# Negated maxima handled per group of four heads, and both halves of a cross-attention group's keys weighed in one step

### Which function is being tuned?

```python
scores = jnp.einsum('bhqd,bhkd->bhqk', qh, kh) / jnp.sqrt(jnp.float32(dh))   # H = 16, dh = 8
attn = jax.nn.softmax(scores, axis=-1)
o = jnp.einsum('bhqk,bhkd->bhqd', attn, vh)
```

### Which lines change?

`neg_split`, `turn_max` and `place` run once for each group instead of once for each unit; in a cross-attention each then handles both halves of the queries (four transposes instead of two, 512 elements a partition in `place` instead of 256). `weigh` runs once for each group, over both `probs_t` slots; the wait of `exp_tile` for a free slot refers to the group's weighing. The ring has 16 entries fewer. The lists of issue order of all five engines are new. Matmuls of `score`, `score_t` and `weigh` and the transposes are the same in number and shape.

```diff
+GROUP_END = {n: i for i, n in enumerate(n for n, (u, b, g, p) in enumerate(UNITS) if p == T_KEYS[u] // TQ - 1)}
+GROUP_OF = [i for i, n in enumerate(GROUP_END) for _ in range(T_KEYS[UNITS[n][0]] // TQ)]
+END_OF = [n for n in GROUP_END for _ in range(T_KEYS[UNITS[n][0]] // TQ)]
-        + [("turn_max", n) for n in ((t - UNIT - 2) // UNIT,) if t % UNIT == 2 and t > UNIT and n not in AT_ONCE]
+        + [("turn_max", n) for n in ((t - UNIT - 2) // UNIT,) if t % UNIT == 2 and t > UNIT and n in GROUP_END and n not in AT_ONCE]
...
             def neg_split(n):
+                i = GROUP_END[n]
+                neg, less, zero = [tile.rearrange("p (q s e) -> p q s e", q=QT, e=2)
+                                   for tile in (neg_max[:, i % 2, :], neg_rest[:, i % 2, :], zeros[:, :])]
...
             def exp_tile(n):
                 if n % UNIT == 0 and n // UNIT >= 3:
-                    act.wait_ge(weighted, n // UNIT - 2)
+                    act.wait_ge(weighted, GROUP_OF[n // UNIT - 3] + 1)
...
             def place(n):
-                rows = q_stack[u][:, b % 2, 2 * g:2 * g + 2, q]
+                rows = q_stack[u][:, b % 2, 2 * g:2 * g + 2, :]
...
             def weigh(n):
                 pe.wait_ge(exped, UNIT * (n + 1))
...
-                for t in range(2):
-                    kt = 2 * p + t
+                for kt in range(kts):
+                    slot, t = (n - p + kt // 2) % 3, kt % 2
                     for j in range(GROUP):
                         at = V_STEP * (GROUP * g + j)
                         last = mm(ps[32 * j:32 * j + V_WIDTH, 4, 0:TQ], v_ones[u][:, b % 2, kt, at:at + V_WIDTH],
-                                  probs_t[:, n % 3, j, t, :], start=kt == 0, stop=kt == kts - 1,
+                                  probs_t[:, slot, j, t, :], start=kt == 0, stop=kt == kts - 1,
                                   tile_position=(0, 32 * j))
...
             def turn_max(n):
-                qts = range(QT) if u == "self" else [p]
                 for s in range(2):
-                    for a, qt in enumerate(qts):
-                        at = (s * len(qts) + a) * P
-                        last = nc.tensor.transpose(out[:, at:at + P], neg_part[:, n % 2, qt, s, :], ident16[:, :])
+                    for qt in range(QT):
+                        at = (s * QT + qt) * P
+                        last = nc.tensor.transpose(out[:, at:at + P], neg_part[:, group % 2, qt, s, :], ident16[:, :])
```

More of the change, by code:

```diff
@@ L161 @@
 STREAM = [x for ring in RING for x in ([("score", ring[1], i) for i in range(products(ring[1]))] if ring[0] == "max" else [])
-          + [ring] + ([("neg", ring[1] // UNIT)] if ring[0] == "max" and ring[1] % UNIT == UNIT - 1 else [])]
+          + [ring] + ([("neg", ring[1] // UNIT)] if ring[0] == "max" and ring[1] % UNIT == UNIT - 1 and ring[1] // UNIT in GROUP_END else [])]
 EXPS = [x for n in range(TILES) for x in (("score_t", n, 0), ("score_t", n, 1), ("exp", n))]
 WEIGHTED = [x for n, (u, b, g, p) in enumerate(UNITS)
-            for x in [("weigh", n)] + ([("heads", n), ("turn", n), ("norm", n)] if p == T_KEYS[u] // TQ - 1 else [])]
+            for x in ([("weigh", n)] if p == T_KEYS[u] // TQ - 1 else []) + ([("heads", n), ("turn", n), ("norm", n)] if p == T_KEYS[u] // TQ - 1 else [])]
 GROUP_NO = {n: i for i, n in enumerate(n for kind, n in WEIGHTED if kind == "turn")}
@@ L213 @@
     "SP": (
-        "CCDCCGGDGDDGDDDDCDDDDDDGGGCCCGDDDDDDDCCGCDCCCCCCCCCCCCLYLZG"
+        "CCCCGDGDGCDGDDDDDDDDDDDGCCCGGGDDDDDDDGCCDCCCCCCCGCCCCCCLLYZ"
     ),
     "POOL": (
-        "GCADAAADAAGACAADAAACAAAAAAAAAAAAAACAACAAAAAAACAAACAAAAAAAAAA"
+        "GCADAAADAAACADGAAAAACAAAAAACACAAAAACAACAAAAA"
     ),
     "ACT": (
-        "CCGGCGCGDCCGDGDGDDCDEEEEGEEWEEDGWEEEEGWEEEEDWGDGCDCEEGEECDEECWEGEGEEWEEEEEWEGWCGCGCEEGEEGEEEECEEGEEW"
-        "GEEEEEEGEWEGEEEEEGEWEEDGEEEEGEEWEEEEWECEEECWEECEEWEECGEEWCEEEECELECEECEEWELCEEELECEWELELEEELECEEWEEE"
@@ L222 @@
-        "EEELEEWEELEWCEEECEEWCEEEECEWECEEWCEEEELCEECLCWEELEECELLELECELEEEWEEELEELWEEEEEEEEELWEELEEEECLEEECWEE"
-        "CEEEECEEWEECLEELEEWEELEEEEEELWLCYYCCYCYCYLYZLZYYZLZLZZLLZZLYYLLYYZYYZYZZZZYZYZZ"
+        "CCGGCGCGDCCGDCGDGDDEDEGEEEEWEEDGWEEEEWEEEEGWDGDCGDECEEECGEECEWEGDGEEWEEEEWEEWGCGCGCEGEEEGEEEEGEEECEW"
+        "GEEEEEEGEEEEWGEEEGEEEWGEEEEEGWEEDEWEECEEECEWEECEEWEEGCWEECEEEEECLECEECEEWLCEEEELEECEWELEELEEEELCWEEE"
+        "EEEEELWEELECEEWEECECEWEECWEEECWEECEEEELECECLWCEECLEELEELLEECLEEEEWEEELELEWEEEEEEEELEWELEEECEELEECEWE"
@@ L224 @@
+        "CEELEELECEWEEELECEEEEWEEEEEELWLCYYCCYCCYYLYZLZYYZLZLZZLLZZLYYLLYYZYYZYZZZZYZYZZ"
     ),
     "DVE": (
[L226 to L229, removed]
@@ L230 @@
-        "LZZZZZLLYYZYZYYZZLYZZ"
+        "CCGCGGGDDAAADAAAAAAAADDAAAAAWAAAWCADAAWAGAAWAAAGDAADAAACCAAGAACAWADAWAAAAAWAAAWAAAAGCACAACAAAAGAAAAA"
+        "AAAAAAWAAAAAAAAAGAWCAAAAAAGAAWAAAAWAAAAAACAWAAAAWAACCAWAAAAWAACAAAAAACAACCALAAAWACALALALAAAACAAAWAAA"
+        "AWALAAAAALAAWAALAACAALWAALCCAALWAAAAALWAACAAAACLAAWALCALALLLAAACACAAAAWACALAAAAAAAAAWLAALAALAAWLAALA"
+        "ALAAAAAWAAALACALAALACACAAWAAAAAAWLCWLWLYLCLYCCYLYLLCLYLLZLYLZYZZYYYYZYZZLZZYYZYYZYLZLZZZLZZLYYZYYZYL"
+        "ZZYZZ"
     ),
@@ L232 @@
     "PE": (
[L233 to L242, removed]
@@ L243 @@
-        "YZZLYZYZZ"
+        "KKKKKKKKKCKCKGKKKKGKKCKGKKKKKKKDCGKKKKKGDKKGAAAAGDAAAAGAADAAAAKAKDAKAEAEEAEDAAEGAAEEEAKDEAEAAEAEWAEA"
+        "EAEEAWGAWEAEAEEWEEEEGAWEEEAAEWAEAEEAEDAAAWAAGWDAAAACGDACEAAEAEAEGCAEAEAEEACADEAEAAEAEWCAEAEEAEAGAWAA"
+        "GEEEEWAEEWAEEDEEAEAEWAEEEAEWGAAWAWAACGACGACCAEEEAGEAEEGAEEAEEEAEACAEEEEAGEAEAEEWAEEEAEGEAAEEAWEAEEAE"
+        "EGEAEAEEWAEEEAEGEAEAEAEAEAEAAEEAWAAEEEGAEAAAEEWEAAEAGEAEAWEAAEAEEAAEAEGAEAAEWAEAEAEAEWGAEAEEAWAAEAEE"
+        "CAEEEEACAWEAECEAEWAEEAEEWCEEAEAEWEAEAEEWCAWEAEAEECEEEEAAWCEAEAEELCAEEEEALACEAEEEACCEEAEEAWAALWEAECEA"
@@ new lines @@
+        "EALEAEEECEEEEAWAEEAEELLEAEAAEEWAEEAAEEALACEAEAAEAEWEEAEAAEAWEEAEELAEEAAEEALEAAEAEAELAWEAEAAEAEWLEAEA"
+        "AEAECWAEAEACAEEEAEWCLEAECAWEAEAEELWEAEEAECEAEWAALWEEACAWCEAEAEECEAEEAELEEAEAEWEECEEALACAWCEACEEAECLA"
+        "EEEEALWLEAEEAECAELEEAEALEAEEAELWAEEEAELEAEEAEEAEEAEWAALEEAAWAEEAEELEAEWEAELAEEALEEAEAELLEAEEAEWEAEEA"
+        "ELWEAELAEEACEEAEECEEAAWAEECAEEEELCAEAEEEWLEAEEEACEAEEAEWEAEAEELEAEEECEWEEEACEEEEWEEEELWEEEELEEEELWWL"
+        "CYYCYLCYCLCYLCLYCYLZYZZYLYLZYYZLZYZYZLZYZLZLZYLZLZYZYLYYZLYZZYZZYZYZYZLZYZYZZ"
@@ L578, in _ @@
             pool.wait_ge(neg_set, 2)
[L580 to L590, removed]
-            def neg_split(n):
-                neg, less, zero = neg_in(neg_max, n), neg_in(neg_rest, n), neg_in(zeros, n)
-                parts = [neg_at(n, j) for j in range(3)]
+            def neg_split(n):
+                i = GROUP_END[n]
+                neg, less, zero = [tile.rearrange("p (q s e) -> p q s e", q=QT, e=2)
+                                   for tile in (neg_max[:, i % 2, :], neg_rest[:, i % 2, :], zeros[:, :])]
+                rows = neg_part[:, i % 2, :, :, :].rearrange("p q s (e r) -> p q s e r", r=HALF)
+                parts = [rows[:, :, :, :, NEG_AT + STEP * j] for j in range(3)]
                 pool.wait_ge(ring_done, RING_AT["max", UNIT * n + UNIT - 1] + 1)
-                if n >= 2:
-                    pool.wait_ge(ring_made, RING_AT["turn_max", n - 2] + 1)
+                if i >= 2:
+                    pool.wait_ge(ring_made, RING_AT["turn_max", list(GROUP_END)[i - 2]] + 1)
                 nc.gpsimd.tensor_tensor(parts[0], neg, zero, ALU.add).then_inc(neg_parted, 1)
-                pool.wait_ge(neg_parted, 4 * n + 1)
+                pool.wait_ge(neg_parted, 4 * i + 1)
                 nc.gpsimd.tensor_tensor(less, neg, parts[0], ALU.subtract).then_inc(neg_parted, 1)
-                pool.wait_ge(neg_parted, 4 * n + 2)
+                pool.wait_ge(neg_parted, 4 * i + 2)
                 nc.gpsimd.tensor_tensor(parts[1], less, zero, ALU.add).then_inc(neg_parted, 1)
-                pool.wait_ge(neg_parted, 4 * n + 3)
+                pool.wait_ge(neg_parted, 4 * i + 3)
                 nc.gpsimd.tensor_tensor(parts[2], less, parts[1], ALU.subtract).then_inc(neg_parted, 1)
@@ L672, in v @@
                 if b >= 2:
-                    act.wait_ge(weighted, END_UNIT[u, b - 2])
+                    act.wait_ge(weighted, GROUPS * (SEG[u, b - 2] + 1))
                 act.wait_ge(v_made[c], V_NO[u, b] + 1)
@@ L682, in keep_heads @@
                 i = GROUP_NO[n]
-                act.wait_ge(weighted, n + 1)
+                act.wait_ge(weighted, i + 1)
                 if i >= 2:
@@ L843, in place @@
             def place(n):
-                u, b, g, qt = UNITS[n]
+                u, b, g, _ = UNITS[n]
                 i = RING_AT["turn_max", n]
                 turned_neg = ps[:, i % 2, :].bitcast(bf16)
-                q = slice(0, TQ) if u == "self" else slice(qt * P, qt * P + P)
-                width = q.stop - q.start
-                rows = q_stack[u][:, b % 2, 2 * g:2 * g + 2, q]
-                if n == 0:
```

(39 more changed lines are left out.)

### What did one profiled run look like?

The page is one execution under the profiler, slowest core; times in us unless marked ns, Lnnn a source line. Parts: engine busy times, 40 slices in busy tenths (PEclk is TensorE's granted clock), DMA queues, the critical chain, the costliest instruction groups (busy, mean ns, idle before and its releaser), DMA issues.

```text
span 321.9 us, 6715 instructions
## 1 busy us (share of the span) xinstructions
PE 306.7 (95%) x2440; PEld 179.7 (56%) x2440; DVE 242.9 (75%) x501; ACT 225.1 (70%) x489; POOL 65.9 (20%) x225
## 2 busy tenths in 40 slices
PE   8889999879899999999999999999999999999996
PEld 4555455534444555555556455455555766757684
DVE  5468889769898987998897997999951647557534
ACT  3447867728778586897964886858778568569680
POOL 9024315132222122323121413221120000000000
PEclk9999999999999999999999999999999999999999
DMA  5355335185300000031000401000000000000001
GB/s 148 80 134 131 109 91 130 36 273 104 92 2 9 3 0 2 8 92 51 2 3 2 106 2 49 2 16 2 4 0 2 0 0 2 0 2 1 0 3 49
DMA packets 17025, 14.02 MB, mean 44 GB/s; under 512 B 1888, under 2 KB 16096, under 8 KB 16864
## 3 DMA queue, kind: packets, MB, share of 16 engines
q1 hardware_dynamic: 15984, 13.06, 15.0%
q10 hardware_dynamic: 1008, 0.52, 0.6%
HBM read 4.92 MB, written 0.52 MB: 17 GB/s over the span
## 4 chain that ended last, share of the span: by engine, by line
PE 76%; DVE 12%; ACT 5%; DMA 2%; issue 2%; ACTq 1%; POOL 0%; DVEq 0%; POOLq 0%
PE ps L1116 13%; PE ps L1076 8%; PE ps L1097 8%; DVE neg_max L871 6%; PE ps L1294 4%; PE ps L1286 4%; PE ps L1272 4%; PE ps L1303 3%; PE ps L1004 3%; PE ps L1236 3%; PE ps L1173 3%; PE ps L1133 2%; PE ps L997 2%; PE ps L1180 2%; PE ps L1256 2%
## 5 line engine op out<-in xcount | busy, mean ns | idle before, releaser
L871 DVE TENSOR_REDUCE neg_max<-ps 128x1 f32<-128x512 f32 (+1 forms) x192 | 125.5, 685 | 18.2 <-PE ps L1097 17.5
L694 ACT ACTIVATE probs_t<-ps 128x512 f32<-128x512 f32 x192 | 106.6, 598 | 32.9 <-PE ps L1076 31.7
L1097 PE MATMUL ps<-k_stack_cross,q_stack_cross 64*128 64x512 bf16 x128 | 41.0, 383 | 0.9 <-issue 0.5
L1076 PE MATMUL ps<-q_stack_cross,k_stack_cross 64*128 64x256 bf16 x256 | 40.6, 273 | 0.2
L600 POOL TENSOR_TENSOR neg_part<-neg_max,zeros 128x4 bf16<-128x4 f32 (+1 forms) x48 | 10.6, 221 | 140.7 <-DVE neg_max L871 140.7
L1116 PE MATMUL ps<-probs_t,v_ones_cross 128*32 128x256 f32 x512 | 34.2, 385 | 0.4 <-DVE heads L883 0.2
L1076 PEld LDWEIGHTS ps<-q_stack_cross,k_stack_cross 64*128 64x128 bf16 x256 | 14.8, 94 | 17.0 <-issue 5.7
L1097 PE MATMUL ps<-k_stack_self,q_stack_self 64*128 64x256 bf16 x128 | 21.0, 273 | 0.6 <-DVE neg_max L871 0.2
L1116 PEld LDWEIGHTS ps<-probs_t,v_ones_cross 128*32 128x32 f32 x512 | 13.7, 109 | 13.3 <-issue 5.0
L919 DVE TENSOR_REDUCE b_neg<-ps 128x1 f32<-128x512 f32 (+1 forms) x24 | 15.4, 685 | 7.1 <-PE ps L1236 7.1
L1076 PE MATMUL ps<-q_stack_self,k_stack_self 64*128 64x256 bf16 x128 | 19.6, 273 | 0.4
(11 more groups left out here) (201 smaller groups left out, 589.4 us busy)
## 6 DMA issues: line engine op xcount, KB each, us to landing
k_stack_cross<-part_pc SPq DMA_DIRECT2D x24, 128.0 KB, 2.4
weights<-w_all SPq DMA_DIRECT2D x1, 1920.0 KB, 9.8
q_stack_self<-part_ps SPq DMA_DIRECT2D x24, 64.0 KB, 2.3
q_stack_cross<-part_qs SPq DMA_DIRECT2D x24, 64.0 KB, 2.0
k_stack_self<-part_ps SPq DMA_DIRECT2D x18, 64.0 KB, 2.1
c_in<-ctx_t SPq DMA_DIRECT2D x4, 256.0 KB, 4.0
weights<-w_all SPq DMA_DIRECT2D x1, 704.0 KB, 4.2
out_t<-b_out_cross SPq DMA_DIRECT2D x4, 128.0 KB, 1.8
```

The source lines that it names most:

```text
L694: nc.scalar.activation(probs_t[:, n // UNIT % 3, n % UNIT, :, :], ps[:, 2 + n % 2, :].rearrange("p (t q) -> p t q", t=2), ACT.Exp, scale=D ...
L871: nc.vector.tensor_reduce(out, src, AX, ALU.max, negate=True).then_inc(ring_done, 1)
L1076: last = mm(ps[:, 2 + n % 2, kt * TQ:(kt + 1) * TQ], k_stack[u][half(h), b % 2, h // 2, key:key + P], q_stack[u][half(h), b % 2, h // 2, : ...
L1097: last = mm(ps[:, at % 2, i * width:(i + 1) * width], q_stack[u][half(h), b % 2, h // 2, qt * P:(qt + 1) * P], k_stack[u][half(h), b % 2, ...
```

### How fast was the old version?

| | before |
|---|---|
| median of 3 runs | 325.45 us (324.8 to 326.39) |
| profiled execution, time / span | 323.71 us / 321.9 us |
| PE busy | 306.7 us (95%) |
| DVE busy | 242.9 us (75%) |
| ACT busy | 225.1 us (70%) |
| POOL busy | 65.9 us (20%) |
| granted TensorE clock | 1.00 |
| chain that ended last, PE's share | 76% |
| `place`, self-attention | 16 times, 743 ns each |
| `place`, cross-attention | 32 times, 476 ns each |
| `weigh`, cross-attention (L1116) | 512 instructions, 34.2 us busy |
| `turn_max` (L1133) | 128 instructions, 15.1 us busy |

### What did the forecast say?

TensorE was taken to bound the kernel where the change acts, with almost nothing to win from waits. The terms 2.1 + 1.3 + 0.5 + 0.5 - 0.8 = 3.6 us, of 325.45, gave 321.8 us, range 318.5 to 325.5.

### Faster or slower?

The edit cost 1.3% of the run time.

| | before | after |
|---|---|---|
| median of 9 runs each | 325.97 us (322.26 to 327.78) | 328.63 us (327.79 to 330.42) |
| ratio after / before | | 1.0128, 95% interval 1.0095 to 1.0161 |
| profiled execution, time / span | 323.71 / 321.9 us | 329.41 / 327.6 us |
| PE busy | 306.7 us | 309.7 us |
| VectorE idle, waiting for scores to reduce | 17.5 us | 22.4 us |

The change makes the kernel slower by 1.3%. The first rows are the two stretches of the earlier trace rows, now for the changed kernel (window, length, busy time of PE, PEld, DVE, ACT and POOL, granted clock, DMA share, GB/s).

A forecast was written before the change was run, and what follows sets the result against it.

The forecast's parts named there:

- coarser work: Cross-attention groups: slots freed only after the whole group's weighing, and scores withheld from VectorE for 1.9 us; 0.8 us lost.
- the 2.1 us of saving: Merged weighing: each of 16 cross-attention groups saves 0.13 us of fill and drain on TensorE, 2.1 us in all.
- the other terms: Gains forecast: weighings 2.1 us, transposes 1.3, fewer breaks in the score stream 0.5, shorter waits 0.5.
- The two reasons given for the term: Probabilities slot free only when the whole group is weighed; scores kept from VectorE for 1.9 us; together 0.8 us.
- busy for 39.66 of 40 us: TensorE from 120 to 160 us: it bounds the kernel there, so removed waits have almost nothing to give.
- A merged weighing was to hold PE for about 1.87 us: Cross-attention weighing: one merged step takes about 1.87 us, where four instructions on each of four column tiles take 1.00.
- The forecasts of 2.1 and 1.3 us: TensorE time saved over 16 cross-attention groups: 2.1 us on merged weighings, 1.3 us on transposes four in a row.
- 0.30 forecast: Transposes on TensorE: four in a row should need about 0.30 us instead of 0.38.
- the 3.3 us of the forecast: VectorE saves 16 times (2 x 476 - 743) ns, 3.3 us, off the path.
- The strongest one named: 16 longer weighings starve VectorE and ScalarE; TensorE waits 0.4 us each, 6.4 us, ending at 327.5; slower by over 0.5%: 0.12.

### Why was the prediction wrong?

The prediction was 321.8 us, in a range of 318.5 to 325.5; the changed kernel took 328.63 us, 1.0128 times the kernel before.

**The main cause.** A cross-attention group has two halves of 256 keys. Before, TensorE weighed the first half as a step of its own, in 12 of 16 groups two or more score tiles ahead of the second. Weighing both halves in one step makes the first half late. With the issue lists kept, that alone took the kernel from 324.3 us (grouped maxima only) to 335.3 us (the same with the merged weighing). So the outcome adds up, in ratios to the step before, as 0.9967 for the grouped maxima, 1.037 for the merged weighing and 0.980 for the new lists, together 1.0128: the merged weighing turns a small gain into the loss. The lateness is the cause and not the length: when ten of sixteen first halves were merely issued 1 to 4 score tiles later, with no step longer than before, the kernel took 333.75 us. When the first half stayed early and both halves were weighed again at the second's place, in blocks of 1.93 us, the added 13.8 us of weighing cost 11.9 us, no more than its work. Before the change the early halves lay in time in which TensorE would otherwise wait, mostly for VectorE to reduce a score and free its bank: that wait is 0.4 us with the halves early, 5.1 with the merged weighing, 4.1 with ten halves merely late, and 0.4 again with the first half early and the long blocks added. A smaller part is the wait for the placed maxima (1.0 us with the halves early, 2.5 merged). At one such place, from a context projection to the next score, 2.12 us pass whether a 1.07 us weighing is in them or not.

**The step that failed.** "Against this stands coarser work ... I count 0.8 us for it." It was a term for a slot of probabilities that comes free late and for scores withheld for 1.9 us, and it should have been a term for when the work is done. In the lists of before it comes to 11.1 us net, so 13 us with the 2.1 us of saving that the prediction counted for the weighing. In the new lists, if the other terms came as forecast (4.4 us won), it and what the lists did together are 2.7 + 4.4 = 7 us, an estimate. The two reasons given for the term are not what costs: in no trace does ScalarE wait for a free slot ahead of an exponential, and the long steps add no more than their work. The error behind it is the reading of "busy for 39.66 of 40 us". The prediction concluded that waits had almost nothing to give, and priced the longer step as if the stretch stayed full. TensorE was full because the early halves filled its waits: the merged weighing in the old lists raised its idle time from 17.0 to 27.1 us. Moving a half leaves a hole where it was and work where there was none to spare.

**The new lists.** The prediction did not price the new order of issue. It wins back 2%: the same steps take 1.0333 of the time before in the old lists and 1.0128 in the new ones. It does not bring the loss to zero. With the new lists kept and the weighing split again, the first half early in the eight groups where its accumulator bank was free, the kernel took 331.2 us (1.0183). So in the new lists the merging is not shown to cost anything by itself, and what the remaining 1.3% consists of was not brought down to one cause.

**What was right.** A merged weighing was to hold PE for about 1.87 us, and does. The weighings' busy time fell by 2.9 us and the transposes' by 2.6 us. The forecasts of 2.1 and 1.3 us were for the time until the next step starts, which is less than busy time, as the end of a step overlaps the next one. Four transposes hold TensorE for 0.33 us at the place read (0.30 forecast). The grouped maxima alone ran at 0.9967 of the kernel before (0.9935 to 1.0000), about 1 us of gain, against 1.3 forecast for the transposes alone. VectorE's placing fell from 27.1 to 23.8 us, the 3.3 us of the forecast. In the changed kernel the 5.5 us won on weighings and transposes came back as 5.6 us more of busy time in the scores, which are the same instructions: they were issued in shorter streams between waits, or at the lower clock. TensorE's whole busy time rose by 3.0 us and its idle time by 2.7 us.

**The way to the other side.** The strongest one named, at 327.5 us, had the long weighings starving VectorE. Its time was near, by luck. TensorE does wait for its ring, as it says, but the length of the weighings is not the cause: with early halves kept and long blocks added, VectorE waited 28.8 us for scores (19.8 without the blocks) and the kernel paid for nothing but the extra work.

**The clock.** In the changed kernel's trace the granted clock falls to 0.51 from 96 us on, after 4 us in which PE was busy for 1.39 and 1.32 of 2 us; it costs 1.7 us. That is in line with the Trainium skill, "TensorE: Matmul & The Clock Gate", section "A second HAM failure mode: psum-queue depth-cycling", by which short idle times between groups of matmuls, in a kernel that cycles through PSUM banks, can make the clock swing between its two levels; here the idle times ahead of the fall are 0.31 us at most, and the clock falls once in this trace. The clock is not what makes the change slower. At equal mean clock, 0.995, four runs of the changed kernel lie at 328.3 to 329.4 us and thirteen of the kernel before at 324.7 to 326.0 us, about 3.5 us apart in the mean. With the lists kept, two runs of the merged weighing at mean clock 1.00 took 334.5 and 334.6 us, and four of the grouped maxima alone at 1.00 took 323.4 to 324.3 us.

### What carries over to other kernels?

Where an engine works through a fixed list in order and shows no idle time, ask of every step that is to be merged or moved what it covers now: its work may be free where it stands. A merged step stands at the place of its last part, so the saving on fill and drain (0.13 us a step here) must be held against the whole first part made late (13.8 us over 16 groups, 0.86 us of work each). Lists of issue order belong to their steps: each kernel here that put other steps into given lists, or the given steps elsewhere, was slower than both fitted kernels, but for the one that only took small steps out.

### What did the runs show of the hardware?

- TensorE's granted clock fell to 0.51 without any long pause: in the 4 us ahead of the fall the gaps that the changed kernel's timeline shows in PE are 0.31 us at most.
- The kernel before shows a lowered mean clock too, in most executions. In the runs beside the experiments, six at a mean clock of 1.00 took 322.5 to 324.3 us, four at 0.993 took 324.8 to 326.0, thirteen at 0.995 took 324.7 to 326.0, three at 0.989 took 326.3 to 328.4, and one at 0.756 took 371.0 and is in no ratio. The time goes with the mean clock, and most of the spread between its runs with it.
- Sixteen float32 matmuls on four column tiles take 1.93 us busy against 2 x 1.07 for two steps of eight. To the next step's start it is 1.87 us against 2 x 1.00.
- Three short matmuls of the scores in a row are busy for 0.49 us, one alone for 0.27: busy time of the same matmuls depends on how closely they follow each other.
